# Routing in pairs of groups, early tile tables, a mask added by a product, and more buffers at the end

### Which function is being tuned?

```python
# layer 2, after causal attention: route every token to two of eight experts
probs = softmax(flat @ router_w.T); tp, ti = top_k(probs, 2)
tp = tp / (sum(tp) + 1e-9)
out = sum over e of weights[:, e] * (silu(flat @ w1[e].T) * (flat @ w3[e].T)) @ w2[e].T
# layer 3, the second graph layer, per frame of 64 nodes
h1, h2, h3 = inp @ W1, inp @ W2, inp @ W3
e = leaky_relu(h1 @ h2.T, 0.2)
e = where(adj > 0, e, -1e12)
h_prime = relu(softmax(e) @ h3)
# layer 4: route again, by flat @ Wg + bg, softmax over the two highest
out = sum over e of w_dense[:, e] * (gelu(flat @ W1[e] + b1[e]) @ W2[e] + b2[e])
```

### What was edited?

Routing handles two groups at once: its tiles hold eight pairs of frames instead of four, the choice and the row numbers are computed once in two steps of the pipeline, and the sixteen scatters of such a batch are issued in two halves, in two steps. The loops of the two routed layers are written out step by step. The tile table and the padding rows move into the stage before, behind its last row numbers, and the small stage ahead of the experts is gone; ACT runs one activation of the experts' function at their start. In the second graph layer PE adds the mask to the scores in their PSUM bank by a product ahead of them (the mask is bf16 now, and is added before the leaky step), ACT copies the frames' own blocks to SBUF, and DVE takes the larger of 0.2 e and e in one operation. The last stage has eight buffers for fetched rows instead of two.

```diff
+PB = 2 * PG
...
+DEPTH = 8
...
+def in_pairs(step):
+
+    for g in range(-3, GROUPS + 4):
+        step(g, g % 4, g // 2)
+
+
+def runs_batch(t):
+
+    return not isinstance(t, int) or 0 <= t < GROUPS // 2
...
-    def tensor_logits(self, pe, bank, flatT, wr):
+    def tensor_logits(self, pe, bank, flatT, wr, half):
+        lo = NE * PG * half
         for p in range(PG):
-            i = pe.matmul(bank[:, NE * p:NE * p + NE], flatT[:, 128 * p:128 * p + 128], wr[:, :],
-                          start=(p == 0), stop=True, skip_group_check=True)
+            i = pe.matmul(bank[:, lo + NE * p:lo + NE * p + NE], flatT[:, 128 * p:128 * p + 128], wr[:, :],
...
-    def tensor_rank(self, pe, g, bank):
-
-
-        pe.wait_ge(*self.both_ready.now(g))
-        pe.wait_ge(*self.step.now(g, 0))
-        r = bank[:, 64:64 + NE * (PG + 1)]
-        pe.matmul(r[:, 0:NE * PG], self.c["tri"][:, :], self.both[:, :, :].rearrange("t p e -> t (p e)"),
+    def tensor_rank(self, pe, t, bank):
+
+
+        pe.wait_ge(*self.both_ready.now(t))
+        pe.wait_ge(*self.step.now(t, 0))
+        r = bank[:, 64:64 + NE * (PB + 1)]
+        pe.matmul(r[:, 0:NE * PB], self.c["tri"][:, :], self.both[:, :, :].rearrange("t p e -> t (p e)"),
                   start=True, stop=False, skip_group_check=True)
-        for q in range(PG):
+        for q in range(PB):
             m = self.both[:, q, :]
-            i = pe.matmul(r[:, NE * (q + 1):NE * (PG + 1)], self.c["ones"][:, :],
-                          bass.AP(m.tensor, m.offset, [m.ap[0], [0, PG - q], [1, NE]]),
-                          start=False, stop=(q == PG - 1), skip_group_check=True)
+            i = pe.matmul(r[:, NE * (q + 1):NE * (PB + 1)], self.c["ones"][:, :],
+                          bass.AP(m.tensor, m.offset, [m.ap[0], [0, PB - q], [1, NE]]),
+                          start=False, stop=(q == PB - 1), skip_group_check=True)
         i.then_inc(self.pe_rank.sem, 1)
 
-    def vector_choose(self, dve, g, bank, with_z):
+    def vector_choose(self, dve, t, bank, with_z):
         c = self.c
 
         def over_e(ap):
...
-        bv = bank[:, 0:NE * PG].rearrange("t (p e) -> t p e", p=PG)
+        dve.wait_ge(*self.pe_logits.now(2 * t + 1))
+        bv = bank[:, 0:NE * PB].rearrange("t (p e) -> t p e", p=PB)
         if self.state.get("bias") is not None:
             b = self.state["bias"]
...
-        pool.wait_ge(*self.step.now(g, 4))
+            eng.wait_ge(self.landed, (i + 1) * (16 * 2 * PB))
+
+    def pool_tag(self, pool, t, flat):
+
+        pool.wait_ge(*self.tagged.before(t, turns=2))
+        pool.wait_ge(*self.step.now(t, 4))
         pool.sem_inc(self.gate.sem, 1)
-        pool.tensor_copy(flat[:, :, C], self.c["ids"][:, bass.ds(g * PG, PG)]).then_inc(self.tagged.sem, 1)
+        pool.tensor_copy(flat[:, :, C], self.c["ids"][:, bass.ds(t * PB, PB)]).then_inc(self.tagged.sem, 1)
         pool.tensor_copy(flat[:, :, C + 1], self.key[:, 0, :]).then_inc(self.tagged.sem, 1)
-        pool.wait_ge(*self.pstep.now(g, 4))
-        pool.wait_ge(*self.tagged.now(g, 1))
+
+    def pool_scatter(self, pool, t, half, flat, dest):
+
+        pool.wait_ge(*self.pstep.now(t, 4))
+        pool.wait_ge(*self.tagged.now(t, 1))
         pool.sem_inc(self.gate.sem, 1)
-        for p in range(PG):
+        for p in range(PG * half, PG * half + PG):
             for k in range(2):
                 pool.indirect_dma_start(out=dest, out_offset=bass.IndirectOffsetOnAxis(ap=self.pos[:, k, p:p + 1], axis=0),
                                         in_=flat[:, p, :], in_offset=None).then_inc(self.landed, 16)
 
 
...
+class Tables:
+
+
+
+    def __init__(self, ctx, nc):
+        def sb(n, shape, dt=F32):
+            return ctx.enter_context(nc.sbuf_tensor("tab_" + n, shape, dt))
+
+        self.tail = sb("tail", [128, NE], I32)
+        self.cneg = sb("cneg", [128, NE])
+        self.ti, self.tj = sb("ti", [128, NE], I32), sb("tj", [128, NE], I32)
+        self.tf = sb("tf", [128, NE])
+        self.cm, self.cum = sb("cm", [128, NE, NE]), sb("cum", [128, NE])
+        self.ge, self.go = sb("ge", [128, TILES, NE]), sb("go", [128, TILES, NE])
+        self.ei, self.off = sb("ei", [128, TILES]), sb("off", [128, TILES])
+        self.rv = sb("rv", [128, TILES])
+        self.table = sb("table", [128, 2, TILES], I32)
+
+    def signals(self, ctx, nc, name):
+        self.chain, self.filled = [take_semaphore(ctx, nc, f"{name}_{n}") for n in ("chain", "filled")]
+
+    def vector(self, dve, c, base, counted):
+
+        dve.wait_ge(*counted)
+        le, iota = c["le"], c["iota"]
+        tail, cneg, ti, tj, tf, cm, cum = self.tail, self.cneg, self.ti, self.tj, self.tf, self.cm, self.cum
+        ge, go, ei, off, rv, table = self.ge, self.go, self.ei, self.off, self.rv, self.table
+        TPE = CAP // TILE
+        n = [0]
+
+        def then(ins):
+            n[0] += 1
+            ins.then_inc(self.chain, 1)
+            dve.wait_ge(self.chain, n[0])
+
+        then(dve.tensor_copy(tail[:, :], base[:, :]))
+
+        then(dve.tensor_scalar(cneg[:, :], c["rev"][:, :], float(CAP), float(TILE - 1 - NE * CAP), ALU.mult, ALU.add))
+        then(dve.tensor_tensor(ti[:, :], base[:, :], cneg[:, :], ALU.add))
+        then(dve.tensor_scalar(tj[:, :], ti[:, :], TILE.bit_length() - 1, None, ALU.logical_shift_right))
+        then(dve.tensor_copy(tf[:, :], tj[:, :]))
+        t = tf[:, :]
+        then(dve.tensor_tensor(cm[:, :, :], le[:, :, :], bass.AP(t.tensor, t.offset, [t.ap[0], [0, NE], [1, NE]]), ALU.mult))
+        then(dve.tensor_reduce(cum[:, :], cm[:, :, :], AX.X, ALU.add))
+
+        u, v = iota[:, :], cum[:, :]
+        then(dve.tensor_tensor(ge[:, :, :], bass.AP(u.tensor, u.offset, [u.ap[0], [1, TILES], [0, NE]]),
+                               bass.AP(v.tensor, v.offset, [v.ap[0], [0, TILES], [1, NE]]), ALU.is_ge))
+        then(dve.tensor_reduce(ei[:, :], ge[:, :, :], AX.X, ALU.add))
+        then(dve.tensor_tensor(go[:, :, :], ge[:, :, :], bass.AP(t.tensor, t.offset, [t.ap[0], [0, TILES], [1, NE]]), ALU.mult))
+        then(dve.tensor_reduce(off[:, :], go[:, :, :], AX.X, ALU.add))
+        then(dve.tensor_tensor(off[:, :], iota[:, :], off[:, :], ALU.subtract))
+        then(dve.scalar_tensor_tensor(out=table[:, 0, :], in0=ei[:, :], scalar=float(TPE), in1=off[:, :],
+                                      op0=ALU.mult, op1=ALU.add))
+        then(dve.tensor_scalar(off[:, :], ei[:, :], float(NE - 1), None, ALU.min))
+        then(dve.tensor_copy(table[:, 1, :], off[:, :]))
+
+        then(dve.tensor_scalar(rv[:, :], off[:, :], -1.0, float(NE), ALU.mult, ALU.add))
+
+    def sync(self, sp, c, rows_in):
+
+        nobody = c["nobody"]
+        sp.wait_ge(self.chain, 1)
+        for e in range(NE):
+            row = sp.value_load(self.tail[0:1, e:e + 1], min_val=0, max_val=NE * CAP)
+            sp.dma_start(rows_in[bass.ds(row, TILE), :].rearrange("(t p) c -> p t c", t=2), nobody[:, 2 * e:2 * e + 2, :])\
+              .then_inc(self.filled, 16)
...
+                        R.tensor_rank(pe, h - 2, bR)
                     project(g + 1)
                     out_product(g - 1)
-                    flat_T(g - 2, b)
+                    flat_T(g - 2, (b - 2) % 4)
                     probs_T(g, 0)
                     probs_T(g, 1)
-                    logits(g - 2)
+                    logits(g - 2, h - 1, b)
                     turned_T(g + 1)
-                    mix(g, b)
-                skewed(pe, step, first=4)
+                    mix(g, b % 2)
...
-                    if runs(g - 2):
-                        R.vector_choose(dve, g - 2, bR, True)
+                    if b % 2 == 1 and runs_batch(h - 1):
+                        R.vector_choose(dve, h - 1, bR, True)
                     head_stats(g + 3)
                     norm(g)
                     out_ms(g - 1)
-                skewed(dve, step, first=4, ahead=3)
+                in_pairs(step)
+                T.vector(dve, c, state["base"], R.pstep.now(GROUPS // 2 - 1, 4))
                 R.vector_weights(dve, True)
+
+            @block.sync
+            def _(sp):
+                T.sync(sp, c, dest)
 
...
-                def step(g, b):
+                def step(g, b, h):
                     roots(g)
-                    if runs(g - 3):
-                        R.pool_scatter(pool, g - 3, flat[1 - b], dest)
-                skewed(pool, step, first=4, ahead=3)
-                R.wait_landed(pool, GROUPS - 1)
+                    if b % 2 == 0 and runs_batch(h - 2):
+                        R.pool_tag(pool, h - 2, flat[b // 2])
+                        R.pool_scatter(pool, h - 2, 0, flat[b // 2], dest)
+                    if b % 2 == 1 and runs_batch(h - 2):
+                        R.pool_scatter(pool, h - 2, 1, flat[b // 2], dest)
+                in_pairs(step)
+                R.wait_landed(pool, GROUPS // 2 - 1)
         clear_taken(nc)
...
+        probe = sb("probe", [128, 1])
...
```

(105 more changed lines are left out.)

213 lines of the change are left out of this document (77 added, 136 removed).

### What does the profiler show before the change?

One profiled execution on the slowest core, in us unless ns is written; L12 is line 12 of the kernel. 1 busy time (PEld: TensorE's weight loads), 2 busy tenths in 40 slices (PEclk: granted clock), 3 DMA queues, 4 the chain that ended last, 5 costly groups with the idle time before them and its releaser, 6 DMA issues. The chain is left out here.

```text
span 1690.6 us, 34581 instructions
## 1 busy us (share of the span) xinstructions
PE 1246.8 (74%) x8704; PEld 1071.3 (63%) x8704; DVE 1017.5 (60%) x3818; ACT 737.0 (44%) x1710; POOL 812.2 (48%) x839
## 2 busy tenths in 40 slices
PE   3988888845787875099999993676662499999920
PEld 2777777724676764088888882555551388988920
DVE  2688888867889894255555555888874222222236
ACT  2555555514766673044444431434440255555510
POOL 3255555561366666334444442467676144444420
PEclk9999999977989896599999996878775699999965
DMA  6100000000010111356666652122111467766647
GB/s 156 30 1 0 0 0 0 1 1 1 14 35 28 33 33 40 90 176 193 196 200 196 192 176 72 54 72 75 57 37 41 141 222 222 214 219 217 222 132 199
DMA packets 134762, 168.55 MB, mean 100 GB/s; under 512 B 17584, under 2 KB 105520, under 8 KB 134704
## 3 DMA queue, kind: packets, MB, share of 16 engines
q1 hardware_dynamic: 98224, 122.49, 24.6%
q0 software_dynamic: 17408, 35.95, 6.1%
q10 hardware_dynamic: 19072, 9.46, 2.0%
HBM read 123.47 MB, written 44.37 MB: 99 GB/s over the span
## 5 line engine op out<-in xcount | busy, mean ns | idle before, releaser
L1589 POOL DMA_INDIRECT rows<-m_yb,m_dsti x288 | 276.6, 960 | 360.1 <-DVE m_dsti L1721 311.4
L1614 PE MATMUL psum<-m_xT,m_w 128*128 128x256 f32 (+1 forms) x864 | 200.7, 382 | 1.3 <-ACT m_xT L1655 1.3
L958 POOL DMA_INDIRECT dispatch<-g_flat,g1r_pos x128 | 133.0, 1039 | 74.7 <-DVE g1r_pos L939 36.9
L1614 PEld LDWEIGHTS psum<-m_xT,m_w 128*128 128x128 f32 (+1 forms) x864 | 149.5, 180 | 29.1 <-ACT m_xT L1655 1.9
L958 POOL DMA_INDIRECT dispatch<-a_flat,a1r_pos x128 | 129.8, 1014 | 69.2 <-issue 38.2
L1688 DVE TENSOR_TENSOR m_yb<-psum,m_w 128x256 f32<-128x256 f32 x72 | 30.6, 425 | 216.3 <-PE psum L1629 216.3
L1670 ACT ACTIVATE m_sg<-psum,m_w 128x256 f32<-128x256 f32 x288 | 117.9, 471 | 90.1 <-PE psum L1619 89.0
L1619 PE MATMUL psum<-m_xT,m_w 128*128 128x256 f32 x576 | 139.9, 386 | 8.2 <-ACT m_xT L1653 8.2
L1663 ACT ACTIVATE m_sg<-psum 128x256 f32<-128x256 f32 (+1 forms) x216 | 78.9, 382 | 143.3 <-PE psum L1614 98.9
L1629 PE MATMUL psum<-m_w,m_sg 128*128 128x128 f32 x1152 | 140.5, 275 | 0.6 <-DVE m_yb L1688 0.6
L1704 DVE TENSOR_TENSOR m_hT<-psum,m_sg 128x256 f32<-128x256 f32 (+1 forms) x216 | 88.4, 422 | 84.2 <-ACT m_sg L1663 81.7
(11 more groups left out here) (248 smaller groups left out, 2895.9 us busy)
## 6 DMA issues: line engine op xcount, KB each, us to landing
m_w<-in_c_wall SPq DMA_DIRECT2D x72, 578.0 KB, 3.7
m_w<-in_c_wall SPq DMA_DIRECT2D x72, 533.0 KB, 3.4
m_xg<-dispatch SPq DMA_DIRECT2D x144, 130.0 KB, 3.6
g1c_y<-rows SPq DMA_DIRECT2D x32, 256.0 KB, 3.3
fin_y<-rows ACTq DMA_DIRECT2D x32, 256.0 KB, 3.6
rows<-m_yb,m_dsti POOLq DMA_INDIRECT x288, 3.0
out<-x SPq DMA_DIRECT2D x16, 256.0 KB, 3.0
dispatch<-nobody SPq DMA_DIRECT2D x24, 130.0 KB, 6.7
```

The lines of the kernel that those rows point to most:

```text
L958: pool.indirect_dma_start(out=dest, out_offset=bass.IndirectOffsetOnAxis(ap=self.pos[:, k, p:p + 1], axis=0), in_=flat[:, p, :], in_offset ...
L1589: pool.indirect_dma_start(out=rows_out, out_offset=bass.IndirectOffsetOnAxis(ap=dsti[j][:, t:t + 1], axis=0), in_=yb[j][:, t, :], in_offse ...
L1614: i = pe.matmul(bank[0:cn, TILE * m:TILE * m + TILE], w[j][:, HID * m + c0:HID * m + c0 + cn], xT[j % 2][:, :], start=(m == 0), stop=True, ...
```

### What were the times without the change?

| | |
|---|---|
| median of three runs | 1697.97 us |
| the profiled execution's own time | 1692.44 us |
| its span in the profile | 1690.6 us |
| mean granted TensorE clock | 0.877 of full speed |
| busy: PE, DVE, ACT, GpSimd | 1246.8, 1017.5, 737.0, 812.2 us |

### Faster or slower?

New time over old: 0.9633, so faster.

The kernel after the change takes 1633.37 us (median of eight runs, 1630.79 to 1638.52) against 1696.97 us before (eight runs beside it, 1691.82 to 1699.21): a ratio of 0.9633, with a 95% interval from 0.9616 to 0.965. The profiled execution took 1634.32 us and its span is 1632.5 us; before it was 1692.44 and 1690.6 us, at the low end of that kernel's times, so the two profiles differ by 58 us where the medians differ by 64.

The account below looks back on a forecast made before the run. DVE was taken to fill both routed layers' steady steps (97.16 of 110, 87.31 of 100 us). 1698 - 18 - 24 + 8 - 21 - 10 = 1633, say 1635 us, 8 in 10 between 1606 and 1664.

Parts of the forecast that it names:

- The tables: Ahead of both expert layers: table work hidden under the scatters, about 10.5 us less per layer, 21 in all.
- The last stage: Last stage: eight buffers instead of two may win 10 of DVE's 30.4 us of waits, if DMA has room.
- The attention layer's steps: Attention layer, steady part: DVE fills the time; routing two groups costs little more than one, 18 us less.
- The layers' ends: End of each routed layer: sixteen scatters start only after the last routing, 4 us more per layer, 8 in all.
- The graph layer's steps: Graph layer, steady part: paired routing and one operation for halved maximum and mask addition, 24 us less.
- the danger: Steady steps: once a step takes under 14 us, GpSimd and the landing of the pair before set the pace.
- Instruction fetch: Both unrolled layers: fetching over the same DMA engines, with scatters delayed, stalls steps beyond savings; about 1715 us; slower 0.03.

### Why was the prediction right in its sum and wrong in most of its terms?

The kernel went from 1697 to 1633 us, and 1635 us had been forecast, by a sum of -18 and -24 us for the steady steps of two layers, +8 for their ends, -21 for the tables and -10 for the last stage. The direction and the places of gain that it named are right, but the closeness of the number is partly luck: the two layers with their ends brought 12 us where 34 were forecast, and the last stage and a line that the forecast overlooked brought 17 more than it had for them.

**What the 58 us between the two profiles are made of.** The main cause is waits taken away outside the two routed layers, not less work in them: 20 us in the two gaps ahead of the experts, 18 us in the last stage and 9 us in the second experts, against 12 us net in the routed layers (13 and 19 us less in their steps, 20 us more at their ends). Built alone into the kernel before, the deeper buffers of the last stage gave a ratio of 0.9904, the early tables 0.9925, the lone activation 0.9926, the pairs with written-out loops 0.9924. These four take off 3.2% together. The kernel after with the old mask and leaky step stands at 0.9659 where the whole change has 0.9633, which is another 0.3; the whole change takes off 3.7%.

**The tables (forecast -21, right).** The table chain took 698.6 to 704.5 us on its own, behind the last scatter, and then a barrier. Behind the last row numbers it is hidden under sixteen scatters, and the gap from the last scatter to the first product fell from 20.7 and 20.8 to 10.5 and 10.6 us. Early tables alone, with groups still routed one by one, left 12.2 us in both gaps: the padding rows were then written until the last scatter was issued, where in the kernel after the last of them is issued 13 us ahead of it, since pairs give the last row numbers earlier. That this makes up the rest is read from the timelines, not from a run of its own.

**The last stage (forecast -10, measured -18).** The mechanism was right, the size too timid: 10 of the 30.4 us of waits for rows was a guess. DVE needs 35 us for its mixing. Of the 30.4 us with two buffers 13.3 were the wait for the first rows, which no buffer shortens (13.5 with eight), and the other 17 went. The DMA engines had room: in the page's last slice, a fortieth of the span, they were busy 7 tenths at 199 GB/s before, and 9 tenths at 289 GB/s after. With the deeper buffers alone the stage went from 55.6 to 37.3 us.

**The lone activation (not forecast, 7 us alone, -9 in the stage after).** One activation on one column ahead of each expert layer's loop ended a load of ACT's function table (ACT_TABLE_LOAD) in every turn of that loop: 34 loads of 1.28 us became two. Alone it took the second experts from 288.0 to 281.0 us, with PE's waits for ACT there going from 8.2 to 1.2 us, and left the first experts at 313.9 us (313.3 before), since there PE had waited for ACT only 1.3 us in all. In the diff it looks like a detail of the start; in the profile before, two rows said what it would do, ACT_TABLE_LOAD x17 and PE's 8.2 us of waits for ACT. This is the step that the forecast left out.

**The attention layer's steps (forecast -18, measured -13).** DVE was the limit and stayed so: 97.2 of 110 us busy before, 95.8 after. Routing for two groups takes as long as for one (3.5 us against 3.3), so two steps in the middle went from about 34.3 to 30.8 us, the 3.5 us of the sum; the shorter steps at the start and the end of the layer gained less. The 13 us are also counted from the shortest of its kind: in four profiles whose steps here are those of the kernel before they took 239.6 to 244.8 us, against 226.4 to 226.5 us in the three with pairs. From 480 to 600 us, in windows of 40 us, the granted clock was 1.00 of full speed (the 2.4 GHz level) in all three profiles with pairs and 0.81 to 0.96, a mix of both levels, in all five without. Since DVE's work alone gives the size, whether the clock added to it is open.

**The layers' ends (forecast +4 each, measured +10.7 and +9.4).** This step of the forecast failed in size: it held against the pairs only that sixteen scatters wait for the last routing, and put 4 us on it. The diff does more: the first group of each pair is routed one step later, and every group is scattered one step later. So when the softmax steps are over, one row of eight scatters more is still to be issued, and such a row holds GpSimd for 10 us, and 11 with a root behind it. GpSimd in the attention layer before, just past the layer's last softmax (641.4 us), issued the scatters of the last four groups in four rows of eight, beginning here:

```profile
644.55 1.06 POOL L958 DMA_INDIRECT dispatch<-a_flat,a1r_pos  x1 [2.23 <-DVE a1r_pos L939]
...
657.56 1.05 POOL L958 DMA_INDIRECT dispatch<-a_flat,a1r_pos  x1 [1.61 <-DVE a1r_pos L939]
...
669.95 1.06 POOL L958 DMA_INDIRECT dispatch<-a_flat,a1r_pos  x1 [1.15 <-DVE a1r_pos L939]
...
685.13 0.98 POOL L958 DMA_INDIRECT dispatch<-a_flat,a1r_pos  x1 [2.10 <-DVE a1r_pos L939]
```

After, with the last softmax at 629.6 us, five groups are left, one row each; 675.23 is not a row's start but the second scatter of the fourth row:

```profile
630.79 1.04 POOL L976 DMA_INDIRECT dispatch<-a_flat,a1r_pos  x1 [0.20 <-issue]
...
646.60 1.05 POOL L976 DMA_INDIRECT dispatch<-a_flat,a1r_pos  x1 [1.98 <-DVE a1r_pos L954]
...
657.76 1.04 POOL L976 DMA_INDIRECT dispatch<-a_flat,a1r_pos  x1 [0.20 <-issue]
...
670.35 0.97 POOL L976 DMA_INDIRECT dispatch<-a_flat,a1r_pos  x1 [2.37 <-DVE a1r_pos L954]
675.23 0.96 POOL L976 DMA_INDIRECT dispatch<-a_flat,a1r_pos  x1 [3.91 <-issue]
...
684.07 0.96 POOL L976 DMA_INDIRECT dispatch<-a_flat,a1r_pos  x1 [0.30 <-issue]
```

The last four groups start 17 us behind the last softmax instead of 3, and a row of eight takes the same 10 us. From there GpSimd's queue sets the end of the layer: 32 scatters and no wait of it longer than 4 us. It starts at 646.6 us where it started at 644.6 before, although the softmax steps were done 12 us earlier. The graph layer shows the same: three rows start behind its last softmax before the change (1275.1, 1287.6 and 1302.9 us), four after. With pairs and written-out loops alone the ends took 62.3 and 48.7 us against 52.7 and 39.7 with written-out loops alone. So pairing by itself gave 11 less 10 us in the attention layer and 4 less 9 us in the graph layer, next to nothing, and the ratios to the kernel before, 0.9924 and 0.9942, differ by less than their intervals are wide.

**The graph layer's steps (forecast -24, measured -19, and by another road).** The forecast named the danger, that GpSimd would set the pace below 14 us a step, but credited pairing and mask with the gain. Writing the loops out, with no pairs, gave 7 us of the 19 (220.2 to 212.8 us), pairing on top 4 (to 208.4), and the new mask and leaky step 4, since the kernel after takes 205.6 us with the old ones and 201.5 with the new. The remaining 3, between 208.4 and 205.6, lie between kernels whose graph layers differ in nothing that the diff shows. What holds the layer now is a ring through two engines, in which each waits for the other in turn. The kernel after, from one pair to the next (start, length, and idle time before and its releaser):

```profile
1161.64 0.17 DVE L954 CAST g1r_pos<-g1r_posf 128x16 int32<-128x16 f32 x1
...
1162.66 1.09 POOL L976 DMA_INDIRECT dispatch<-g_flat,g1r_pos  x1 [2.63 <-DVE g1r_pos L954]
...
1172.36 0.96 POOL L976 DMA_INDIRECT dispatch<-g_flat,g1r_pos  x1 [0.30 <-issue]
1173.34 1.05 POOL L2147 TENSOR_TENSOR g_rs<-g_ve,half 128x4 f32<-128x4 f32 x1
1174.38 1.00 POOL L2154 TENSOR_TENSOR g_rs<-g_ve,half 128x4 f32<-128x4 f32 x1
...
1175.41 1.28 DVE L2120 TENSOR_SCALAR g_flat<-x,g_mv,g_rs 128x128 f32<-128x128 f32 x4 [3.85 <-POOL g_rs L2154]
...
1183.82 0.22 DVE L862 TENSOR_TENSOR g1r_lg<-psum,W_bg 128x64 f32<-128x64 f32 x1
...
1189.42 0.17 DVE L954 CAST g1r_pos<-g1r_posf 128x16 int32<-128x16 f32 x1
```

DVE writes the row numbers at 1161.6 us; GpSimd issues eight scatters until 1173.3 us, and only then the two small roots that DVE has waited 3.85 us for; DVE then works almost without a gap through one step and the next routing until it writes row numbers again at 1189.4 us. Scatters, roots, one step of DVE and the routing stand in one row, about 28 us long, and the DVE work that pairing saves lies mostly outside of it: with pairs and written-out loops alone two steps in the middle took 29.1 us, with written-out loops alone 29.0. So the 1 us of the new leaky step counts once in a pair, in the step with the routing: with the old mask and leaky step back in the kernel after, a pair of steps took 28.9 instead of 28.1 us, not 2 us more.

**Instruction fetch (the way to a slower kernel, 1715 us).** It did not come: written-out loops alone made the kernel faster (0.9942), and the queues marked instruction moved 0.89 MB after and 0.65 MB before, 0.2% of the DMA engines' time both times.

### What carries over to other kernels?

Before counting operations in a diff, list what each engine waits for at the seams between stages, and look for ACT_TABLE_LOAD with a count that equals a loop's turns: here the gaps ahead of the experts, the waits for rows in the last stage and one such row were worth 47 of 58 us, and pairing by itself, its longer ends counted, next to nothing. Work saved on one engine counts only as far as it lies on the ring that sets the step; when a small result that another engine needs stands in a queue behind eight slow issues, that queue is the ring. Batching over a pipeline's steps lengthens its end by a step, and if another engine's queue sets that end, the end can take back all that the steps gained.

### What did the runs show of the hardware?

- A table load of 1283 ns was made in each of 17 turns of a loop whose activations all belong together; one activation of the same function ahead of the loop left one load per expert layer. An engine with a lot of idle time hid it: ACT was 44% busy over the kernel, and PE lost 8.2 us in the second experts.
- Written-out loops raised DVE's busy share in the graph layer from 87.31 to 90.45 of 100 us, with steps of 14.5 instead of 15.6 us.
- On DVE the small routing operations cost 0.19 us at 32 elements and 0.22 us at 64, so two groups cost little more than one.
- Behind the first scatter of a layer's last group but one GpSimd stood idle for 3.91 us in the attention layer (row 675.23 above) and 3.92 us in the graph layer, 3.13 and 3.21 us before the change, and the profile names nothing that it waited for. No run here explains it.
